# Order of two waits in a sequential scan, and order of two kinds of matmul blocks in the last phase of an expert retrieval

### What is the reference?

```python
def cell(h, x):                                  # second block, 128 steps
    gi = x @ W_ih + b_ih; gh = h @ W_hh + b_hh
    r = sigmoid(i_r + h_r); z = sigmoid(i_z + h_z); n = tanh(i_n + r * h_n)
    return (1.0 - z) * n + z * h
def _derivative(q, p, drive, coupling, bias):    # third block, 4 times in each of 128 steps
    dq = q - q ** 3 / 3.0 - p + drive + tanh(q) @ coupling.T + bias
    dp = EPSILON * (q + ALPHA - BETA * p)
```

```python
de = down_embed[indices]; ue = up_embed[indices]
z = einsum('btd,bthkd->bthk', h, de)
z = silu(z * softmax(sc, axis=-1))
out = einsum('bthk,bthkd->btd', z, ue)
```

### Which lines change?

In `end`, the wait for TensorE's evaluation (`k_mm`) is named ahead of the wait for VectorE's own sum (`k_S`). In the last phase, TensorE's order is `scatter` of the next tile's quarter ahead of `combine` of this tile's quarter, and VectorE adds the finished tile after it has built the next one-hot operands.

```diff
             def end(t,k):
                 P=view(psk[k%2])
+                e.wait_ge(k_mm,t*4+k+1)
                 ch.after(at['S'])
-                e.wait_ge(k_mm,t*4+k+1)
                 n_v=ch.did(stt(m4(v[:]),P[:,1],cs[k]*US,m4(Sk[:])))
...
             for i in range(NTL):
                 for q in range(4):
+                    scatter(i+1,q)
                     combine(i,q)
-                    scatter(i+1,q)
...
             for i in range(NTL):
                 for q in range(3): pairs_hot(4*i+8+q)
-                result(i)
                 weights_hot(i+2)
                 pairs_hot(4*i+11)
+                result(i)
```

### Where does the old version spend its time?

The page is one execution under the profiler, slowest core; times in us unless marked ns, Lnnn a source line. Parts: engine busy times, 40 slices in busy tenths (PEclk is TensorE's granted clock), DMA queues, the critical chain, the costliest instruction groups (busy, mean ns, idle before and its releaser), DMA issues. The chain is left out here.

```text
span 5331.8 us, 197005 instructions
## 1 busy us (share of the span) xinstructions
PE 4882.3 (92%) x83712; PEld 3841.1 (72%) x83712; DVE 2845.8 (53%) x16413; ACT 1518.5 (28%) x6006; POOL 281.8 (5%) x859
## 2 busy tenths in 40 slices
PE   7899969799999999999996599999899999899978
PEld 3345644589999999999996588789899999344433
DVE  4211011378888888888887735675533331344411
ACT  1100111234444434444433222233321111333320
POOL 0010010000110101101101000000000000000000
PEclk7799989655555555555555599999989999899989
DMA  2201421000000000000001000033400000100000
GB/s 78 99 33 77 161 86 49 14 4 5 5 5 5 5 5 5 5 5 5 5 5 50 13 9 2 33 86 93 135 3 3 2 2 3 41 12 17 17 21 31
DMA packets 54335, 163.72 MB, mean 31 GB/s; under 512 B 13873, under 2 KB 18097, under 8 KB 48192
## 3 DMA queue, kind: packets, MB, share of 16 engines
q1 hardware_dynamic: 47456, 134.89, 7.6%
q0 software_dynamic: 3712, 12.29, 0.7%
q10 hardware_dynamic: 2304, 4.20, 0.2%
HBM read 129.63 MB, written 17.17 MB: 28 GB/s over the span
## 5 line engine op out<-in xcount | busy, mean ns | idle before, releaser
L620 PE MATMUL k_ps<-k_hl,k_wlo 128*128 128x8 f16 x16384 | 608.7, 169 | 154.8 <-ACT k_hl L696 150.2
L620 PEld LDWEIGHTS k_ps<-k_hl,k_wlo 128*128 128x128 f16 x16384 | 526.2, 105 | 239.5 <-ACT k_hl L696 175.4
L624 PE MATMUL k_ps<-k_hl,k_whi 128*128 128x16 f16 x16384 | 588.7, 174 | 0.1
L624 PEld LDWEIGHTS k_ps<-k_hl,k_whi 128*128 128x128 f16 x16384 | 516.1, 104 | 0.6 <-DVE k_lz L824 0.2
L620 PE MATMUL g_ps<-g_hl,g_wlo 128*128 128x8 f16 x12288 | 436.7, 168 | 40.9 <-DVE g_hl L774 35.8
L624 PE MATMUL g_ps<-g_hl,g_whi 128*128 128x16 f16 x12288 | 441.6, 174 | 0.0
L620 PEld LDWEIGHTS g_ps<-g_hl,g_wlo 128*128 128x128 f16 x12288 | 387.1, 104 | 47.1 <-DVE g_hl L774 41.2
L696 ACT ACTIVATE k_hl<-k_q 128x32 f16<-128x32 f32 x768 | 176.2, 229 | 782.3 <-DVE k_q L731 782.3
L624 PEld LDWEIGHTS g_ps<-g_hl,g_whi 128*128 128x128 f16 x12288 | 387.1, 104 | 0.1
L1217 DVE TENSOR_TENSOR HQ<-p_ior,p_pm 128x2048 f32<-128x2048 f32 x64 | 146.3, 2290 | 289.9 <-PE p_sim L1041 289.9
L1445 DVE TENSOR_REDUCE t_NM<-t_ps 128x1 f32<-128x512 f32 x256 | 165.0, 686 | 211.9 <-PE t_ps L1314 211.9
(11 more groups left out here) (321 smaller groups left out, 9034.5 us busy)
## 6 DMA issues: line engine op xcount, KB each, us to landing
GRZ<-expert_places SPq DMA_DIRECT2D x64, 512.0 KB, 4.9
m_w<-in_w_dram SPq DMA_DIRECT2D x8, 2816.0 KB, 10.3
m_w<-in_w2a_dram SPq DMA_DIRECT2D x8, 1280.0 KB, 12.7
GRZ<-in_ue_dram SPq DMA_DIRECT2D x8, 1024.0 KB, 7.8
XT<-in_xT_dram SPq DMA_DIRECT2D x1, 4096.0 KB, 12.4
a_x<-in_x_nat_dram SPq DMA_DIRECT2D x4, 1024.0 KB, 18.1
expert_rows<-m_zero SPq DMA_DIRECT2D x1, 4096.0 KB, 23.5
m_xr<-expert_rows POOLq DMA_DIRECT2D x8, 512.0 KB, 4.0
```

Source lines behind the costliest of these rows:

```text
L620: T.matmul(P[:,j,1,:],lo[:,kc,(m0+j)*128:(m0+j+1)*128],x[:,kc,0,:],start=(j==0 and kc==0),stop=False,skip_group_check=True)
L624: i=T.matmul(P[:,j,:,:],hi[:,kc,(m0+j)*128:(m0+j+1)*128],x[:,kc,:,:],start=False,stop=kc==KC-1,skip_group_check=True)
```

### How long did it take before?

| | |
|---|---|
| time, median of 3 (lowest to highest) | 5344.21 us (5337.22 to 5351.23) |
| the profiled execution: its time, its span | 5333.42 us, 5331.8 us |
| TensorE matmul busy over the span | 4882.3 us (92%) |
| VectorE busy, ScalarE busy | 2845.8 us (53%), 1518.5 us (28%) |
| evaluations run | 1124 to 3057 us of the span |
| last phase of the retrieval runs | 3867 to 4533 us of the span |
| `combine`: TensorE and its weight loader idle before it for ScalarE's `r_mem` | 67.1 us, 32 times |
| one VectorE operation of `pairs_hot` or `weights_hot` (two in `weights_hot`) | 2.29 us |
| one `combine`, 64 matmuls as the trace has them | 7.41 us |
| the first evaluation of a step: starts of the last VectorE operation before `k_v`, and of `k_v` | 2643.78 and 2643.90 us |
| the fourth evaluation of a step: the same | 2641.86 and 2642.01 us |
| starts of the first `scatter` and of the first `combine` | 3866.6 and 3883.1 us |

### Faster or slower?

Change in run time: -1.8%.

| | before | after |
|---|---|---|
| time, median | 5347.72 us (5337.22 to 5354.28, 4 runs) | 5250.36 us (5242.83 to 5259.1, 4 runs) |
| ratio | | 0.9823, 95% interval 0.9808 to 0.9838 |
| profiled execution: its time, its span | 5333.42 us, 5331.8 us | 5259.1 us, 5257.5 us |
| scan: start of its first `k_v` sum to start of its last `k_qn` sum | 1932.8 us | 1880.6 us |
| last phase of the retrieval: start of the first `scatter` to start of the last matmul of `combine` | 661.8 us | 610.1 us |

In the two profiled executions the stretches that the change touches are 52.2 and 51.7 us shorter. The rest of the span is 29.6 us longer there.

What follows compares the result with a forecast made beforehand. The prediction took the scan's chain through TensorE, VectorE and ScalarE, and TensorE in the retrieval's last phase, as bounds. It counted 26 us from the scan and 28 us from the retrieval, together 54 us: 5290 us, range 5272 to 5320.

Steps and rivals of the forecast that it cites:

- The wait that is late should be named first, which saves 0.08 us an evaluation: Scan, VectorE's first sum: naming TensorE's late wait first starts it about 0.08 us sooner after the last matmul run.
- The swap counts 512 times: Scan: the 0.08 us is saved in all 512 evaluations, 41 us before deductions.
- the same discount (26 of 31): Scan: of 31 us summed over the steps, 26 us counted, since some meets TensorE's other matmuls.
- In a step with gates, 0.02 + 0.08 + 0.08 + 0.04 us: Scan: savings of a gated step's four evaluations; VectorE's earlier operations limit the first to 0.02 us; 96 such steps.
- The deduction for TensorE's other matmuls: Scan: some of the 31 us saved meets other matmuls on TensorE, so 26 us was counted.
- A tile's first block no longer waits for ScalarE's copies, 28 us: Retrieval's last phase: earlier spreading hides the copies and weight building, except at the start; 30.6 - 2.6 = 28 us.
- The addition of the result, moved behind, delays nothing: Retrieval's last phase: VectorE adding the finished tile after building the next weights causes no delay.
- A slower time, 5357 us, if the wait named first were the costly one: Scan: the first-named wait costs 0.08 us extra, 41 us lost against 28 won; slower given chance 0.03.

Runs made afterwards that it cites:

- the first filler: Kernel before with 16 extra float32 128x128 matmuls ahead of the wait of each tile's first block, tiles 1 to 15, nothing reordered: 5353.37 us, ratio 1.0007.

### Why the prediction missed: both mechanisms held, two terms were too small

The kernel became 97 us faster, from 5347.7 to 5250.4 us; 54 us had been forecast. In the profiled executions 52 us come from the scan and 52 us from the retrieval's last phase. The parts are additive: with the wait order changed alone the kernel took 5292.1 us, with the retrieval's edits alone 5292.2 us, against 5341.9 us without either. The two stretches gained 104 us, 50 more than forecast: 26 of these are evaluations that the prediction did not count (512 for 1,024), and 24 are TensorE's lower clock behind each gap, which it left out.

**The wait that is late should be named first, which saves 0.08 us an evaluation: right, at 0.07.** From the last matmul run to VectorE's first sum it was 0.68 us, and is 0.61; an evaluation without gates went from 1.87 to 1.80 us. The guess that order alone is the cause was tested elsewhere: with two other late waits, for ScalarE, moved from first to second place, each of two products started 0.07 us later, and a step of the cell alone took 4.39 instead of 4.25 us. The trace shows the wait that is named second as an instruction of its own on VectorE's queue, 0.021 us long and ahead of the sum: 1,024 of them at the line of TensorE's wait before; afterwards none there, and 1,024 more at the line of VectorE's own wait, while by its operands the sum carries the wait named first. Why this costs 0.07 us is not shown. A reading that fits all runs is that a wait in an instruction of its own must be over before the sum can be handed on, so that this handing on comes after a late wait. The Trainium skill states on its page "Perfetto Trace Analysis", under "Identifying Dependency Chains", that extra wait conditions may be put in semaphore instructions ahead of an instruction. Here the trace agrees; which of the waits that is, and that it costs 0.07 us when late, is what these runs add.

**The swap counts 512 times: wrong, and the larger of the two faults.** The prediction took the scan for 128 steps of four evaluations, of which 96 have gates. It has 256, 224 with gates; the page of the kernel before gave it away with 1,024 rows of the first sum, `k_v`. The forecast of 26 us was for half the evaluations. Its own terms with the right counts, 224 x (0.02 + 0.08 + 0.08 + 0.04) + 32 x 4 x 0.08, are 59.5 us, and with the same discount (26 of 31) 50. Measured: 52.2 us, 55.7 with the swap alone.

**In a step with gates, 0.02 + 0.08 + 0.08 + 0.04 us: nearly right as a sum, 0.20 for 0.22, but the first term in part by luck.** From tanh to tanh, in means over 220 such steps, the four evaluations became 0.01, 0.07, 0.06 and 0.06 us shorter. The prediction gave the first one little because VectorE's own queue would hold its sum back. That is right in kind, but the sum there still gained 0.05 us (0.700 to 0.650 from the last matmul run), and with one VectorE sum taken out of its way a further 0.03. What took most of this gain back stands on TensorE: in 12 of 16 steps the matmuls of the cell's feed-forward part come ahead of that evaluation, and there its first matmul started 0.37 us after tanh instead of 0.31; in the other 4 it stayed at 0.28. The deduction for TensorE's other matmuls, 5 us of 31, was right in kind too.

**A tile's first block no longer waits for ScalarE's copies, 28 us: right, but only half of what a gap costs.** The waits fell from 32.6 us to none in front of the blocks, and at the start of the phase 4.7 us of waiting for the next weights appeared, as forecast. The phase became 51.7 us shorter, not 28. The missing 24 us are the lower clock behind each gap, which the prediction put at nothing: after 2.04 us of idleness TensorE's granted clock was 0.50 (1.2 GHz) instead of 1.00 (2.4 GHz) for about 3 us, and the 64 matmul rows of the block took 8.91 instead of 7.41 us, 1.5 us in each of the 15 tiles behind the first. (The first tile's block is slow in both kernels, 9.2 and 8.4 us: TensorE comes to it at 0.50 already.) With nothing reordered, and the gap filled with useless matmuls of its own length, the phase took 640.0 us instead of 661.8. The rows that the prediction used held it already: a mean of 285 ns where the median matmul takes 275.

**The addition of the result, moved behind, delays nothing: right, and needed.** With TensorE's new order but VectorE's old one, TensorE waited 5.3 us in front of each tile's first spreading, and the phase took 731.7 us.

**A slower time, 5357 us, if the wait named first were the costly one:** this did not happen. With a third wait named last in the changed kernel, for a result long there, the scan took 1876.9 us, no more than without it.

With 256 steps and the price of the clock the forecast would have been 50 + 28 + 24 = 102 us, against 104 in the two stretches and 97 between the medians.

### What carries over to other kernels?

Count how often a saving happens from the instruction counts of the page, not from the source: a fault of two there is a fault of two in the gain. In a chain that crosses engines, name the late wait first, ahead of waits that are long satisfied; on VectorE, where it was tried, that was worth 0.07 us at each crossing, and 1% of this kernel over 1,024 crossings. Price a gap of TensorE by what follows as well as by its length: compare the first matmuls behind it with the median, here 1.5 us on top of 2.04. If the gap can't be closed by another order, useless matmuls of the gap's length get that part back; twice as many got nothing. When work is reordered on one engine, look for what the engine that feeds it does in between: without the second edit the first one lost 70 us.

### What did the runs show of the hardware that was not expected?

A gap of 2.04 us was enough, in each of the 15 tiles behind the first, to bring TensorE back at 1.2 GHz, in the middle of a phase that ran at 2.4 GHz before and after it. In the scan the granted clock is 0.50, 1.2 GHz (window from 1123 to 3000 us in the kernel after, TensorE busy for 1739.4 of the 1877 us by its rows). What would bring it to the upper level was not tried.

Two float32 128x128 matmul rows stand in the trace for one matmul of the program (16 fillers gave 31 or 32 rows, 3.7 us), which made the first filler twice as long as meant.
